# Six-layer stage: five of the twelve stacking transfers of a unit are issued from ScalarE's queue

**Profile.** The page is one execution under the profiler, slowest core; times in us unless marked ns, Lnnn a source line. Parts: engine busy times, 40 slices in busy tenths (PEclk is TensorE's granted clock), DMA queues, the critical chain, the costliest instruction groups (busy, mean ns, idle before and its releaser), DMA issues.

```text
span 2587.8 us, 32244 instructions
## 1 busy us (share of the span) xinstructions
PE 2220.2 (86%) x11288; PEld 882.6 (34%) x11288; DVE 1693.5 (65%) x3937; ACT 1137.7 (44%) x1863; POOL 143.1 (6%) x143
## 2 busy tenths in 40 slices
PE   7999989889998897887887888788788878867898
PEld 3333333533333563223323222332322233232433
DVE  5766767645666678755775675577568557754464
ACT  3333333122223333663665566366546636644311
POOL 0000000011110210000000000000000000010000
PEclk9999999799999898897999799799979979988999
DMA  3000000300000110000100010010001000030000
GB/s 146 1 1 1 1 1 1 115 1 1 1 1 1 52 27 19 25 1 25 41 3 9 18 43 1 25 43 2 17 10 43 1 25 26 2 102 1 1 1 8
DMA packets 38032, 54.33 MB, mean 21 GB/s; under 512 B 5073, under 2 KB 34546, under 8 KB 36338
## 3 DMA queue, kind: packets, MB, share of 16 engines
q1 hardware_dynamic: 37874, 52.28, 6.4%
HBM read 32.34 MB, written 0.52 MB: 13 GB/s over the span
## 4 chain that ended last, share of the span: by engine, by line
PE 39%; DVE 10%; ACT 8%; issue 4%; SPq 1%; DMA 0%; ACTq 0%; DVEq 0%
PE ps L2116 7%; PE ps L2096 5%; ACT big L2601 4%; PE ps L2077 4%; DVE C_nm L2778 4%; PE ps L2244 2%; PE ps L2161 2%; PE ps L2351 2%; PE ps L2256 2%; PE ps L2347 2%; PE ps L2372 2%; PE ps L2263 2%; ACT big L2681 2%; PE ps L2272 2%; PE ps L2221 1%
## 5 line engine op out<-in xcount | busy, mean ns | idle before, releaser
L2778 DVE TENSOR_REDUCE C_nm<-ps 128x1 f32<-128x512 f32 x768 | 501.1, 684 | 183.4 <-PE ps L2077 179.1
L2601 ACT ACTIVATE big<-ps 128x512 f32<-128x512 f32 x768 | 427.9, 595 | 231.0 <-PE ps L2096 220.5
L2077 PE MATMUL ps<-C_attn 62*128 62x512 bf16 x768 | 275.1, 416 | 60.3 <-DVE C_nm L2778 52.0
L2096 PE MATMUL ps<-C_attn 64*128 64x512 bf16 x768 | 253.0, 396 | 63.1 <-ACT big L2601 52.5
L2116 PE MATMUL ps<-big,C_attn 128*32 128x512 f32 x1536 | 213.2, 628 | 13.3 <-ACT big L2601 13.3
L2077 PEld LDWEIGHTS ps<-C_attn 62*128 62x128 bf16 x768 | 63.2, 94 | 303.2 <-DVE C_nm L2778 165.9
L2096 PEld LDWEIGHTS ps<-C_attn 64*128 64x128 bf16 x768 | 59.3, 93 | 275.9 <-ACT big L2601 206.0
L2681 ACT ACTIVATE big<-ps,C_biasx 77x512 f32<-77x512 f32 x192 | 115.6, 679 | 58.0 <-PE ps L2248 57.9
L879 DVE TENSOR_REDUCE A_nm<-ps 128x2 f32<-128x1024 f32 x64 | 77.7, 1214 | 87.8 <-PE ps L609 87.5
L797 ACT ACTIVATE A_p<-ps 128x1024 f32<-128x1024 f32 x64 | 65.6, 1025 | 111.0 <-PE ps L637 110.8
L797 ACT ACTIVATE B_p<-ps 128x1024 f32<-128x1024 f32 (+1 forms) x64 | 45.0, 703 | 149.7 <-PE ps L641 149.7
(11 more groups left out here) (414 smaller groups left out, 3785.4 us busy)
## 6 DMA issues: line engine op xcount, KB each, us to landing
C_attn<-C_first SPq DMA_DIRECT2D x144, 128.0 KB, 2.4
C_w<-in_C_w SPq DMA_DIRECT2D x6, 1090.0 KB, 5.1
C_attn<-in_D_ew SPq DMA_DIRECT2D x4, 1536.0 KB, 10.6
big<-in_B_ew SPq DMA_DIRECT2D x8, 514.0 KB
normw_later<-in_norm_w SPq DMA_DIRECT2D x1, 2304.0 KB, 16.0
A_w<-in_A_w SPq DMA_DIRECT2D x2, 1024.0 KB, 11.6
A_w<-in_A_w SPq DMA_DIRECT2D x2, 768.0 KB, 8.8
B_w<-in_B_w SPq DMA_DIRECT2D x1, 1536.0 KB, 9.9
```

The source lines that it names most:

```text
L2077: pe.matmul(ps[:, bank, :], lhsT=qs[side(hp, MAX_ROW), b, 2 * q + pq, t * P:(t + 1) * P], rhs=ks[side(hp, MAX_ROW), b, 2 * q + pq, :], sta ...
L2096: pe.matmul(ps[:, bank, :], lhsT=ks[side(1 - hp, HALF), b, 2 * q + pq, kt * P:(kt + 1) * P], rhs=qs[side(1 - hp, HALF), b, 2 * q + pq, :], ...
L2601: act.activation(prob[:, kt % 2, pq, 1 - hp, :], ps[:, bank, :], ACT.Exp, scale=SCALE)\
L2778: dve.tensor_reduce(nm[:, q % 2, t, pq, hp:hp + 1], ps[:, bank, :], AX.X, ALU.max, negate=True).then_inc(emptied[bank], 1)
```

**Starting point.**

| | before |
|---|---|
| median of three | 2590.1 us |
| profiled execution, its own time | 2589.37 us |
| span of the profile | 2587.8 us |
| TensorE matmuls busy | 2220.2 us (86%) |
| VectorE busy | 1693.5 us (65%) |
| ScalarE busy | 1137.7 us (44%) |
| GpSimd busy | 143.1 us (6%) |
| mean granted TensorE clock | 0.931 of full speed |
| stacking transfers `C_attn<-C_first` | 144 on SyncE's queue, 128 KB each, 2.4 us to landing |

**Computes.**

```python
for i in range(6):
    xn = adaln(x, noise_emb, n1_w[i], n1_b[i])
    q, k, v = split(xn @ qkv_w[i].T, 3)
    q = rope(q.reshape(B, L, 16, 8))
    k = rope(k.reshape(B, L, 16, 8))
    scores = einsum('bqhd,bkhd->bhqk', q, k) / sqrt(8)
    a = softmax(where(mask, -inf, scores)) @ v
    x = x + a @ so_w[i].T
    ...        # cross-attention and a feed-forward follow
```

**Patch.** The three transfers of the key's first part and the two of its second part are taken out of SyncE's list. ScalarE issues them, each set right behind the cast that writes the part, after waiting until that cast is complete. The transfers of the query's three parts (six) and of the key's last part (one) stay on SyncE's queue. All twelve still count on the same semaphore.

```diff
--- before.py
+++ after.py
@@ -2464,18 +2464,12 @@
                             load(layer(n) + 1)
                         sp.wait_ge(parts_q, 2 * n + 1)
                         stack(n, 0, 0)
-                    if s in at["PART_K"]:
-                        sp.wait_ge(parts_k, 2 * n + 1)
-                        stack(n, 1, 0)
                     if s in at["PART_Q2"]:
                         sp.wait_ge(parts_q, 2 * n + 2)
                         stack(n, 0, 1)
                     if s in at["LAST_Q"]:
                         sp.wait_ge(q_p3, n + 1)
                         stack(n, 0, 2)
-                    if s in at["PART_K2"]:
-                        sp.wait_ge(parts_k, 2 * n + 2)
-                        stack(n, 1, 1)
                     if s in at["LAST_K"]:
                         sp.wait_ge(k_p3, n + 1)
                         stack(n, 1, 2)
@@ -2616,6 +2610,11 @@
                     bank = arrived(act, ("cT", c, k))
                     act.activation(cT[:], ps[:, bank, :], ACT.Copy).then_inc(emptied[bank], 1)
 
+                def stack_key(n, part):
+                    for r, combo in enumerate(COMBOS):
+                        if combo[1] == part:
+                            act.dma_start(ks[r:P:8, n % B, :, :], parts[:, 1, part, :]).then_inc(stacked, 16)
+
                 def copy_norm(key, n, i):
                     k = 3 + layer(n) * 3 + i
                     b = n % B
@@ -2647,12 +2646,16 @@
                         if n:
                             act.wait_ge(stacked, n * 16 * 2 * len(COMBOS))
                         act.activation(parts[:, 1, 0, :], full[:, 1, :], ACT.Copy).then_inc(parts_k, 1)
+                        act.wait_ge(parts_k, 2 * n + 1)
+                        stack_key(n, 0)
                     if s in at["PART_Q2"]:
                         act.wait_ge(q_rem, n + 1)
                         act.activation(parts[:, 0, 1, :], rem[:, 0, :], ACT.Copy).then_inc(parts_q, 1)
                     if s in at["PART_K2"]:
                         act.wait_ge(k_rem, n + 1)
                         act.activation(parts[:, 1, 1, :], rem[:, 1, :], ACT.Copy).then_inc(parts_k, 1)
+                        act.wait_ge(parts_k, 2 * n + 2)
+                        stack_key(n, 1)
                     for q in hits(at["COPY_MAX"], s):
                         copy_max(n, q)
                     if n == 0 and s == at["EXP"][0]:
```

**Effect.** New time over old: 1.0084, so slower.

The changed kernel takes 2613.59 us (median of four runs, 2608.85 to 2617.3); the kernel before took 2590.4 us beside it (four runs, 2586.89 to 2591.11). The ratio is 1.0084, 95% interval 1.0063 to 1.0104: 0.84% slower, or 23 us.

A forecast was written before the change was run, and what follows sets the result against it. The prediction took TensorE to be fed by VectorE and ScalarE where the change acts, with ScalarE's hold-up exposed in odd units. It summed 2590 + 14 (odd units) + 2 (even units) = 2606 us, range 2594 to 2620.

The forecast's parts named there:

- The place: Parts' casts: ScalarE has no idle time in odd units until four exponentials end, but is mostly idle in even units.
- The price of an issue: Issuing queue: one transfer costs 0.600 us, so five issues move 3.0 us a unit from SyncE's queue to ScalarE's.
- The strongest way to the other side: Odd units: far cheaper issues on ScalarE's queue bring landing forward up to 1.5 us a unit, about 2580 us; faster 0.07.
- The exposed part of the hold-up: Odd units: ScalarE's work moves back about 3.1 us, 2.4 exposed, the rest hidden in VectorE waits; six units give 14 us.
- Late parts and late transfers: Odd units: second casts, GpSimd's last part and last transfers slip, and first scores wait for landing; no separate size given.
- The even units: Even units: second cast slips about 0.7 us, SyncE ends near where it ended; 0.3 us for each of six, 2 us.

**Why the prediction was right, and where its sum was not.**

The forecast was 2606 us, slower; measured were 2613.6 us, 0.84% slower (0.63 to 1.04%).

**The main cause.** Five transfers that ScalarE issues hold it up by about 3.1 us in each odd unit, where it has exponentials of the unit before to make and TensorE waits for them. One part of the loss is the gap in TensorE's work that follows. The other is that the granted TensorE clock then stays at half for 10 to 14 us behind the casts instead of about 3. With the five issues in the odd units alone the kernel took 2616.8 us, in the even units alone 2588.9 us (before 2591.8). With no transfer moved, and ScalarE making five useless copies at the same place, it took 2615.5 us (before 2596.8 beside it).

The two parts can be told apart in the profiles. Take the five stretches from the first stacking issue of an odd unit to that of the next even unit, 675.3 us in sum in the kernel before, 64.9 us of them at half clock (2 x (1 - granted clock) x length, read in windows of 1 us). TensorE does the same 666 matmuls in each, whatever the kernel. What these stretches grew by, in us, split into TensorE's idle and busy time:

| changed kernel or variant | growth | idle | busy | more at half clock |
|---|---|---|---|---|
| the change, all units | 20.8 | 7.5 | 13.3 | 44.4 |
| five issues, odd units only | 20.4 | 9.6 | 10.8 | 37.5 |
| five issues behind all casts, odd only | 16.6 | 10.8 | 5.8 | 20.5 |
| five copies, odd only | 20.8 | 10.0 | 10.8 | 37.5 |
| two issues, odd only | 27.6 | 4.1 | 23.5 | 75.1 |
| two copies, odd only | 22.6 | 3.3 | 19.3 | 61.4 |
| five issues, even units only | 1.7 | -0.4 | 2.1 | 6.8 |

Busy time grew by 0.28 to 0.31 us for each us more at half clock in all seven. Idle time grew by 7.5 to 10.8 us where ScalarE was held up for some 3 us a unit, and by 3.3 or 4.1 us where it was held up for 1.2 to 1.5 us. So the gap counts by its length, and the clock comes on top. In the changed kernel the clock is the larger part, with the issues behind all casts the smaller. No run set the clock by itself: these shares are read from one profile of each kernel, and are not shown by a test of their own.

**The place: right.** The prediction said that ScalarE has no slack in the odd units and much in the even ones. The five stretches that begin at an odd unit grew by 20.8 us, and the whole profile by 19.2 us.

**The price of an issue: right.** 0.6 us was taken over from SyncE's queue; ScalarE's showed 0.620 us, three issues 1.86 us and two 1.19 us. The strongest way to the other side, a much cheaper issue on ScalarE's queue, did not happen. The Trainium skill, page DMA: Bandwidth & Descriptors, section Rules for kernel authors, has it that spreading transfers over several issuing engines brings no bandwidth and saves only sequencer issue time. The profile agrees: the time to landing was 2.4 us on one queue and 2.4 and 2.8 us on two, and what left SyncE's queue was 3 us of issue time, which came back as 3.1 us of ScalarE's.

**The exposed part of the hold-up, 2.4 of 3.1 us a unit: too large, and a term was missing beside it.** The idle time that TensorE gained in the changed kernel is 7.5 us in five stretches, 1.5 us a unit. The clock was not in the sum, and took 13.3 us of busy time in the same stretches, 2.7 us a unit. Another reading gives nearly the same: in the kernel with two issues per odd unit, stretches of one program took 136.45 us with 13.7 us at half clock and 144.25 us with 41.0 us, which is 0.29 us for each us at half clock, or 13 us for the 44.4 us more of the changed kernel. Whole runs at one mean clock bear it out: at 0.923 the kernel before took 2602.35 and 2603.7 us, and the one with five copies 2611.18, 2611.66 and 2615.91 us, so there the hold-up costs about 10 of 18.7 us. The prediction came near the total by luck: an overstated term covered part of a missing one.

**Late parts and late transfers: right as an observation, wrong as a step of the loss.** The prediction said that the second cast, the last parts and the last transfers would slip, and that first scores wait for the landing. They did slip: in the odd unit that starts at 1284.09 us before and at 1288.52 us after, SyncE's last issue ended 10.72 us after its first, before 8.91 us. But the wait for the landing was short and rare to begin with. In the kernel before, TensorE's matmuls waited for it in two of the six odd units, for 0.28 and 0.25 us:

```profile
1069.16 0.39 PE L2077 MATMUL ps<-C_attn 62*128 62x512 bf16 x2 [0.28 <-DMA C_attn<-C_first]
...
1294.88 0.39 PE L2077 MATMUL ps<-C_attn 62*128 62x512 bf16 x2 [0.25 <-DMA C_attn<-C_first]
```

In the changed kernel they waited for it in none. And with the five issues put behind all casts, where no part was late and the last issue ended after 7.67 us, the kernel still took 2614.3 us.

**The even units, 2 us: too large.** The second key cast slipped by 0.8 us there, about as forecast, but nothing waited for it: the first scores' weights loaded 10.50 us after the first issue before and after, and the kernel with issues in the even units alone had a ratio of 0.9985 (0.9964 to 1.0005).

**Still open.** Why the clock stays low longer after such a gap. Behind the casts of an odd unit it was at half for about 3 us at most in the kernel before, and for up to 7 us with issues in the even units alone. With five issues in the odd units it was 7 to 17 us, and with two issues 10 us or more in four odd units but about 3 us in the first and the last. The longest gap, 3.05 us behind five issues in one block, was followed by 10 us. So a hold-up makes a long stretch far more likely and does not fix its length. The Trainium skill, page TensorE: Matmul & The Clock Gate, section Part 1: The HAM clock gate, says that the default state is the throttled one and that activity releases it. The rows agree in the direction: the clock fell in the gap or right behind it and rose after TensorE had been fed again; no run here separated what decides the moment.

**What to carry to other kernels.**

An issue of a transfer is work of the engine whose queue it is on, 0.6 us here, though no row counts it as busy. Before moving one, read the timeline at that place, not the engine's mean share: ScalarE was busy 44% of the span, had room in the even units and none in the odd ones. Where TensorE waits for the engine that is held up, count the matmuls behind the gap at the lower clock too. Here that was 13 of the 21 us by which the stretches with the gap grew, and a hold-up of 1.3 us cost in total nearly as much as one of 3.2 us (2612.5 and 2615.5 us, with useless copies).

**What was not expected of the hardware.**

- The total cost of a hold-up did not follow its length: 2615.3 us with two issues and 2616.8 us with five; 2612.5 us with two copies and 2615.5 us with five. At equal mean clock it did: two copies cost about 3 us (2599.46 us at 0.927 and 2601.53 us at 0.926, where the kernel before took 2596.77 us and 2598.16 or 2598.51 us), five about 10 us.
- The mean granted clock alone spreads one program widely. The kernel before ran from 2583.32 us at 0.934 to 2607.37 us at 0.921, nearly as much as the change costs. Comparing runs at equal clock separated the two terms.
- With more time at half clock the same 666 matmuls show 119 us of busy time instead of 111 us, and a 512-column matmul is shown with 0.60 us instead of 0.39 us. The stretch as a whole was 7.8 us longer (144.25 against 136.45 us) for 27.3 us more at half clock, or 0.29 us for each.
